# Differential attention: 64-column strips on the tensor engine in place of 32-column strips, values in the key ring, doubled token tiles

## The chip, the cores and the metric

One core of one Trainium2 chip runs the whole kernel. The metric is the device time in microseconds (us), the median of several executions. Engines: PE is the tensor engine's matmuls, PEld its weight loads, ACT the scalar engine, DVE the vector engine, POOL the GpSimd engine, SP the engine that issues the transfers.

## The reference, cut to what matters

64 sequences of 64 tokens with 128 features go through two decoder layers, with a layer norm after each of six blocks. The change touches one of the six, the differential self-attention of the second layer (16 heads of width 64, two attentions per head, causal):

```python
s1 = einsum('bshd,bthd->bhst', q1, k1) * scale      # and s2 from q2, k2
a1 = softmax(where(causal, s1, -1e30)); a2 = softmax(where(causal, s2, -1e30))
o  = einsum('bhst,bthd->bshd', a1, v1) - lam * einsum('bhst,bthd->bshd', a2, v2)
x  = layernorm(x + (o.reshape(B, S, h * dh) * (1 - 0.8)) @ Wo)
```

The blocks before it are two 16-head attentions and a feed-forward block; after it come a latent cross-attention and a mixture of eight experts.

## The kernel before, in words

`differential_attention_phase` works on 32 pairs of sequences (128 tokens, the 128 partitions). The 16 heads are done in two halves `d = 0, 1` of 8 heads; `n = 2 * i + d` counts the halves, 64 in all. Query and key weights are multiplied together beforehand (`w_score`), so a head's scores need only the tokens `xT` and one product of it, `keys`. Each engine has its program written out by hand in a function `pair(i)`, called for 34 values of `i` (a pipeline: keys and scores of pair `i`, mixes and values of pair `i - 1`, the normalisation of pair `i - 2`); the middle pairs run in a hardware loop (`pairs`). Order between engines is kept by counting semaphores (`wait_ge`, and `wait`, which takes counts that may be absent).

PE's program for one half `n` is, in this order:

- `key_bank(n, d, 0)` and `key_bank(n, d, 1)` (line 1493): each fills one PSUM bank of `ring` (two banks, used in turn) with four products of `w_score` and `xT`. Every product is written as four matmuls, one for each strip of 32 weight columns (`strips`), whose result lands on 32 partitions.
- `mixes(n - 2, d)` (lines 1507 and 1510): the tokens (`x_rep`, 32 rows of weights by 128 columns, four row strips) mixed by the transposed probabilities (`probT`), into the four banks `ps_mix`. ACT (line 1644) and DVE (line 1737) then copy these banks to `mix`.
- `key_bank(n, d, 2)` and `key_bank(n, d, 3)`. ACT copies each key bank to `keys` (line 1618).
- `values(n - 2, d)` (line 1523): `mix` times the value weights `wv`, again in strips of 32 columns, into the first bank of `ps_mix`; ACT copies it to `oT` (line 1657).
- `scores(n)`: `xT` times `keys`. Its eight matmuls (lines 1534 and 1539) have 32 weight columns each, because each of four quarters of the tokens has its own keys; then the causal mask is added by matmuls of `identb` in `strips` (lines 1544 and 1548).
- for `d = 1` also `transpose_x(i + 1)` (line 1485) and the output product `oT` times `wo` (line 1591), both in `strips`.

A float32 matmul is two instructions on PE (two passes), a bf16 one is one; so a key bank is 4 products x 4 strips x 2 = 32 instructions, and a row of the trace with x64 for line 1493 is two banks. SP's `load_rep` (line 1445) fetches `x_rep` for pair `i` after the mixes of pair `i - 1` are done (`mix_done`, 2i), as there is one buffer.

Of the kernel before, what the change touches and what calls it, by code (L numbers as in the profile page):

```python
# [26 lines left out]
ACT = mybir.ActivationFunctionType  # L27
AX = mybir.AxisListType

P = 128  # L30
B, S, D = 64, 64, 128
NPAIR = B * S // P
# [13 lines left out]
def wait(eng, sem, count):  # L46

    if not isinstance(count, int) or count > 0:
        eng.wait_ge(sem, count)
# [1297 lines left out]
def differential_attention_phase(core, ctx, x_in, x_out, cat_out, ctx_in, early, inputs, ffn, latent):  # L1347
# [9 lines left out]
    with ExitStack() as own:  # L1357
        def sb(name, shape, dt=F32):
            return core.sb(f"diff_{name}", shape, dt, ctx)

        def sem(name):
            return core.sem(f"diff_{name}", own)
# [6 lines left out]
        latent.scratch(ctx)  # L1369
        tri = sb("tri", [P, L], BF16)  # L1370
        x_res = sb("x_res", [P, D])
        x_rep = sb("x_rep", [P, 2, D])
        xT = sb("xT", [P, P])
        keys = sb("keys", [P, 2, HS, P])
        prob, probT = sb("prob", [P, 2, WIDE]), sb("probT", [P, 2, WIDE])
# [10 lines left out]

        gb_loaded, x_loaded, ctx_loaded, res_loaded = (inputs.gb_loaded, inputs.x_loaded, inputs.ctx_loaded,
                                                       sem("res_loaded"))
        rep_loaded = sem("rep_loaded")
        y_stored, lat_stored, ctx_stored = latent.y_stored, latent.lat_stored, latent.ctx_stored  # L1390
        tri_done = sem("tri_done")
        xt_done, xT_ready = sem("xt_done"), sem("xT_ready")
# [11 lines left out]
        rstd_done = [sem(f"rstd_done{n}") for n in range(3)]  # L1404
        block = own.enter_context(nc.Block())

        strips = [slice(32 * n, 32 * (n + 1)) for n in range(4)]

        def pairs(eng, pair, between=None):

            for i in range(4):
                pair(i)
                if between:
                    between(i)
            with eng.Fori(4, NPAIR - 2) as i:
                pair(i)
            for i in range(NPAIR - 2, NPAIR + 2):
                pair(i)
                if between:
                    between(i)  # L1420

# [11 lines left out]
        @block.sync  # L1433
        def _(sp):
            def store_cat(i, at, tile, sem_):
                for b in range(2):
                    sp.dma_start(cat_out[bass.ds(2 * i + b, 1), at:at + S, :].rearrange("o p d -> p (o d)"),
                                 tile[b * S:(b + 1) * S, :]).then_inc(sem_, 16)

            def load_rep(i):  # L1440
                for b in range(2):
                    src = x_in[bass.ds(i, 1), b * S:(b + 1) * S, :].rearrange("o (th p) d -> p (o th) d", p=L)
                    for qi in range(2):
                        at = (2 * b + qi) * L
                        sp.dma_start(x_rep[at:at + L, :, :], src).then_inc(rep_loaded, 16)

            def pair(i):
                if more(i):
                    sp.wait_ge(xt_done, i + 1)
                    sp.dma_start(x_t[:, :], rows(x_in, i + 1)).then_inc(x_loaded, 16)  # L1450
                if have(i, 1):
                    wait(sp, z_done, i - 1)
                    sp.dma_start(x_res[:, :], rows(x_in, i - 1)).then_inc(res_loaded, 16)
                if have(i):

                    wait(sp, mix_done, 2 * i)
                    load_rep(i)
                    sp.wait_ge(ctx_done, i + 1)
                    store_cat(i, 0, ctx_n, ctx_stored)
                    if more(i):  # L1460
                        sp.dma_start(ctx_t[:, :], rows(ctx_in, i + 1)).then_inc(ctx_loaded, 16)
                if have(i, 2):
                    sp.wait_ge(y_done, i - 1)
                    sp.dma_start(rows(x_out, i - 2), y[:, :]).then_inc(y_stored, 16)
                if have(i, 2) and more(i - 2):
                    sp.wait_ge(lat_done, i - 1)
                    store_cat(i - 2, S, lat, lat_stored)

            def feed_forward_stored(i):
                if i == 0:  # L1470
                    for par in range(2):
                        sp.wait_ge(ffn.stored[par], 16 * (ffn.NG // 2))

            ffn.sync(sp, drain=True)
            pairs(sp, pair, lambda i: (feed_forward_stored(i), latent.sync(sp, i)))

        @block.tensor
        def _(pe):
# [16 lines left out]
                                                start=True, stop=True)  # L1495
                last.then_inc(k_done, 1)

            def mixes(n, d):

                pe.wait_ge(pT_done, n + 1)  # L1500
                wait(pe, mix_act, 2 * n)
                wait(pe, mix_dve, 2 * n)

                wait(pe, o_copied, n)
                for q in range(4):
                    at = slice(L * q, L * (q + 1))
                    nc.tensor.matmul(ps_mix[q][:, :], x_rep[at, 0, :], probT[at, d, 0:2 * LO], start=True, stop=False)
                for q in range(4):
                    at = slice(L * q, L * (q + 1))
                    last = nc.tensor.matmul(ps_mix[q][:, LO:2 * LO], x_rep[at, 1, :], probT[at, d, 2 * LO:WIDE],  # L1510
                                            start=False, stop=True)
                last.then_inc(mix_done, 1)

            def values(n, d):

                pe.wait_ge(mix_act, 2 * (n + 1))
                pe.wait_ge(mix_dve, 2 * (n + 1))
                for t in range(4):
                    for att in range(2):
                        for at in strips:  # L1520
                            par = at.start // HD1
                            tokens = mix[:, att:4 - att:3 - 2 * att, 2 * t + par, :, :].rearrange("p f b l -> p b f l")
                            last = nc.tensor.matmul(  # L1523
                                ps_mix[0][at, t * P:(t + 1) * P].rearrange("p (b f l) -> p b f l", b=2, f=2),
                                wv[att][:, 4 * d + t, at], tokens, start=(att == 0), stop=(att == 1))
                last.then_inc(o_done, 1)

            def scores(n):
# [20 lines left out]
                                            start=False, stop=True)  # L1549
                last.then_inc(s_done, 1)  # L1550

            def pair(i):
                for d in range(2):
                    n = 2 * i + d
                    if have(i):
                        if d == 0:
                            pe.wait_ge(xT_ready, i + 1)
                            key_bank(n, d, 0, k_copied, 4 * n)

                            key_bank(n, d, 1, z_done, i - 1)  # L1560
                        else:
                            key_bank(n, d, 0, k_copied, 4 * n)
                            key_bank(n, d, 1, k_copied, 4 * n)
                    if have(i, 1):
                        pe.wait_ge(rep_loaded, 64 * i)
                        mixes(n - 2, d)
                    if isinstance(i, int) and i == NPAIR:
                        if d == 0:

                            pe.wait_ge(sub_done, 4 * NPAIR)  # L1570
                        latent.transposes(pe, (0, 1) if d == 0 else (4, 5))
                    if have(i):
                        key_bank(n, d, 2, k_copied, 4 * n + 1)
                        key_bank(n, d, 3, k_copied, 4 * n + 2)
                    if have(i, 1):
                        values(n - 2, d)
                    if isinstance(i, int) and i == NPAIR and d == 0:
                        latent.transposes(pe, (2, 3))
                    if have(i):
                        if d == 0:  # L1580
                            pe.wait_ge(tri_done, 4)
                            pe.wait_ge(ffn.z_done, ffn.NG)
                        scores(n)
                    if d == 1 and more(i):
                        transpose_x(i + 1)
                    if d == 1 and have(i, 1):

                        pe.wait_ge(o_copied, 2 * i)
                        for t in range(HS):
                            for at in strips:  # L1590
                                last = nc.tensor.matmul(ring[1][at, 0:D], oT[:, t // 4, t % 4, at], wo[:, t, :],
                                                        start=(t == 0), stop=(t == HS - 1))
                        last.then_inc(wo_done, 1)
# [12 lines left out]
        def _(act):  # L1606
# [17 lines left out]
                cols = prob[:, d, LO:WIDE] if part == 0 else prob[:, d, 0:LO]  # L1624
                nc.scalar.activation(cols, cols, ACT.Exp).then_inc(exp_done, 1)

            def pair(i):
                for d in range(2):
                    n = 2 * i + d
                    done = have(i, 1) if d == 0 else have(i)  # L1630
# [21 lines left out]
                    if have(i, 1):  # L1652

                        act.wait_ge(o_done, n - 1)
                        if d == 0:
                            wait(act, wo_done, i - 1)
                        nc.scalar.activation(oT[:, d, :, :].rearrange("p t e -> p (t e)"), ps_mix[0][:, :], ACT.Copy)\
                            .then_inc(o_copied, 1)
                    if isinstance(i, int) and i == NPAIR and d == 0:
                        latent.copies(act, (2, 3))  # L1660
# [9 lines left out]
        def _(dve):  # L1670
# [39 lines left out]
                dve.wait_ge(sum_done, 2 * n + 2)  # L1710
                nc.vector.reciprocal(inv_sum[:, d, :, :], row_sum[:, d, :, :]).then_inc(inv_done, 1)  # L1711

            def pair(i):
                for d in range(2):
                    n = 2 * i + d
                    done = have(i, 1) if d == 0 else have(i)
# [74 lines left out]
        def _(pool):  # L1791
# [22 lines left out]
                                        inv_sum[:, d, 1, :, None].to_broadcast([P, HS, L]), ALU.mult)\  # L1814
                    .then_inc(p_done, 1)

            def pair(i):
                for d in range(2):
                    n = 2 * i + d
                    if have(i, 1) if d == 0 else have(i):  # L1820
# [808 lines left out]
```

## Time and profile before

| | |
|---|---|
| median of three runs | 1610.88 us (1610.17 to 1611.63) |
| the profiled execution's own time | 1610.17 us |
| its span in the trace | 1608.4 us |
| granted clock of PE, mean of the span | 0.992 |
| differential attention in the span | about 392 to 1002 us |
| PE busy, whole span | 1545.9 us (96%) |
| DVE, ACT, POOL busy | 1224.0, 915.4, 676.8 us |

Times are those of the hardware profiler in one execution; a span leaves out what lies before the first and behind the last instruction, 1.8 us here. A matmul's start is recorded, its end is modelled, so the distance between starts of neighbouring groups of instructions tells how fast PE goes. In a row of the timeline the first number is the start in us from the span's start, the second the time from the first start to the last end of the merged instructions, and `xN` their count. Behind the names stand the shapes: `128*32 128x128` is a weight tile of 128 rows and 32 columns, with 128 columns streamed past it.

### The profile page before, as it was taken

What the parts mean: (1) busy time and instruction counts of PE and PEld (TensorE: products, weight loads), DVE (VectorE), ACT (ScalarE), POOL (GpSimd) and SP (SyncE); (2) the same over time, 40 slices, a digit from 0 to 9 for tenths busy, and PEclk for the clock granted to TensorE, in tenths of its full rate; (3) what the DMA queues carried; (4) which work ended last, traced back from release to release, by engine and by line L of the source; (5) the groups of instructions that cost most, each with busy time, mean ns of one, the idle gap of its engine ahead of it and who ended that gap; (6) DMA issues with size and microseconds to landing.
All of it is one profiled execution on the core that took longest, in us unless ns stands there. A gap on an engine that the chain in (4) does not pass through costs nothing. (4 is left out here: it accounts for less than half of the span.)

```text
span 1608.4 us, 72839 instructions
## 1 busy us (share of the span) xinstructions
PE 1545.9 (96%) x28420; PEld 1316.6 (82%) x28420; DVE 1224.0 (76%) x3513; ACT 915.4 (57%) x2620; POOL 676.8 (42%) x1068
## 2 busy tenths in 40 slices
PE   7999999999999999999999999999999999999795
PEld 5887788787778888888788787799999999999664
DVE  6889888677777777777777776578888888888664
ACT  5777777643545545554554554566666666666251
POOL 3666656511333333333333333234444444444345
PEclk9999999999999999999999999999999999999998
DMA  3214312111131100111110011121212212122231
GB/s 102 72 46 114 80 54 57 48 54 46 51 73 31 29 26 26 28 27 28 31 29 26 26 30 29 42 60 48 64 48 59 62 44 64 48 59 60 82 114 35
DMA packets 157669, 82.55 MB, mean 51 GB/s; under 512 B 17641, under 2 KB 153115, under 8 KB 157568
## 3 DMA queue, kind: packets, MB, share of 16 engines
q1 hardware_dynamic: 154800, 77.68, 18.0%
q0 software_dynamic: 2048, 3.15, 0.6%
q8 instruction: 68, 1.11, 0.3%
q10 hardware_dynamic: 720, 0.33, 0.1%
q14 instruction: 33, 0.27, 0.1%
HBM read 61.03 MB, written 21.27 MB: 51 GB/s over the span
## 5 line engine op out<-in xcount | busy, mean ns | idle before, releaser
L1493 PE MATMUL bank<-diff_xT,diff_w_score 128*32 128x128 f32 x8192 | 249.1, 273 | 1.7 <-DVE diff_z L1723 0.9
L1493 PEld LDWEIGHTS bank<-diff_xT,diff_w_score 128*32 128x32 f32 x8192 | 219.2, 110 | 25.0 <-issue 19.2
L1618 ACT ACTIVATE diff_keys<-bank 128x512 f32<-128x512 f32 x256 | 152.3, 595 | 148.6 <-PE bank L1493 148.4
L2097 ACT ACTIVATE lat_prob<-bank,lat_neg_max 128x128 f32<-128x128 f32 x512 | 181.1, 367 | 94.5 <-DVE lat_neg_max L2252 93.7
L1808 POOL TENSOR_TENSOR diff_prob<-diff_prob,diff_inv_sum 128x512 f32<-128x512 f32 x64 | 67.0, 1047 | 337.9 <-DVE diff_inv_sum L1711 337.9
L2314 POOL TENSOR_TENSOR lat_prob<-lat_prob,lat_inv_sum 128x512 f32<-128x512 f32 x128 | 133.4, 1042 | 146.3 <-DVE lat_inv_sum L2234 145.4
L2020 PE MATMUL bank<-lat_catT,lat_query 128*128 128x128 f32 x1024 | 139.2, 279 | 2.3 <-ACT lat_query L2108 2.1
L1988 PE MATMUL bank<-lat_catT,lat_w_score 128*128 128x128 f32 x1024 | 137.9, 278 | 3.1 <-issue 2.5
L2008 PE MATMUL bank<-lat_w_vo,lat_ctxT 128*128 128x128 f32 x1024 | 130.3, 275 | 1.1 <-ACT lat_ctxT L2120 1.1
L1988 PEld LDWEIGHTS bank<-lat_catT,lat_w_score 128*128 128x128 f32 x1024 | 124.4, 192 | 4.8 <-issue 3.8
L2020 PEld LDWEIGHTS bank<-lat_catT,lat_query 128*128 128x128 f32 x1024 | 124.4, 192 | 4.7 <-ACT lat_query L2108 3.7
L2008 PEld LDWEIGHTS bank<-lat_w_vo,lat_ctxT 128*128 128x128 f32 x1024 | 122.1, 192 | 1.3 <-ACT lat_ctxT L2120 1.3
L1998 PE MATMUL bank<-lat_probT,lat_c_rep 32*128 32x256 f32 x2048 | 119.5, 380 | 2.4 <-DVE lat_z L2222 2.4
L1998 PEld LDWEIGHTS bank<-lat_probT,lat_c_rep 32*128 32x128 f32 x2048 | 102.0, 185 | 11.0 <-issue 2.6
L2108 ACT ACTIVATE lat_query<-bank 128x512 f32<-128x512 f32 x128 | 76.9, 600 | 56.5 <-PE bank L1988 56.3
L599 POOL TENSOR_TENSOR low_k_diag<-low_kT,low_head_of 128x512 f32<-128x512 f32 x64 | 66.5, 1039 | 98.3 <-ACT low_kT L463 98.3
L2228 DVE STREAM_TRANSPOSE lat_probT<-lat_prob 128x512 f32<-128x512 f32 x128 | 90.8, 709 | 21.1 <-POOL lat_prob L2314 13.7
L1771 DVE STREAM_TRANSPOSE diff_probT<-diff_prob 128x768 f32<-128x768 f32 x64 | 62.6, 979 | 56.3 <-POOL diff_prob L1812 54.7
L2097 ACT ACTIVATION_READ_ACCUMULATOR lat_prob<-bank,lat_neg_max 128x1 f32 x512 | 104.7, 205 | 0.0
L1523 PE MATMUL bank<-diff_mix,diff_raw_qkv 128*32 128x128 f32 x2048 | 103.1, 273 | 1.0 <-DVE diff_mix L1737 1.0
L1523 PE MATMUL bank<-diff_mix,diff_wv 128*32 128x128 f32 x2048 | 103.1, 273 | 0.0
L1737 DVE COPY diff_mix<-bank 128x512 f32<-128x512 f32 x128 | 82.5, 686 | 19.1 <-PE bank L1510 18.9
(274 smaller groups left out, 3688.4 us busy)
## 6 DMA issues: line engine op xcount, KB each, us to landing
lat_c_rep<-cat SPq DMA_DIRECT2D x128, 128.0 KB
stage<-low_y SPq DMA_DIRECT2D x64, 64.0 KB, 1.6
diff_x_rep<-stage SPq DMA_DIRECT2D x128, 32.0 KB, 1.7
lat_c_t<-cat SPq DMA_DIRECT2D x32, 128.0 KB, 2.2
exp_w<-in_L_ffn_w_dram SPq DMA_DIRECT2D x16, 256.0 KB, 3.0
expert_rows<-latw_zeros SPq DMA_DIRECT2D x4, 548.0 KB, 6.5
exp_rows<-expert_rows SPq DMA_DIRECT2D x8, 274.0 KB, 3.6
low_x_t<-in_x_dram SPq DMA_DIRECT2D x32, 64.0 KB, 1.9
```

The source lines that it names most:

```text
L1493: last = nc.tensor.matmul(ring[(k + d) % 2][at, j * P:(j + 1) * P], w_score[:, H1 * (k // 2) + HS * d + 4 * (k % 2) + j, at], xT[:, :], st ...
L1523: last = nc.tensor.matmul(ps_mix[0][at, t * P:(t + 1) * P].rearrange("p (b f l) -> p b f l", b=2, f=2), wv[att][:, 4 * d + t, at], tokens, ...
L1618: nc.scalar.activation(keys[:, k // 2, 4 * (k % 2):4 * (k % 2) + 4, :].rearrange("p h t -> p (h t)"), ring[(k + d) % 2][:, :], ACT.Copy).t ...
L1737: nc.vector.tensor_copy(mix[:, q % 2::2, :, q // 2, :], ps_mix[q][:, :].rearrange("p (f h l) -> p f h l", f=2, h=HS))\
L1988: last = nc.tensor.matmul(ps_g[:, h * P:(h + 1) * P].rearrange("p (b s) -> p b s", b=2), w_score[:, 4 * c + h, :], catT[:, par, :, S:T], s ...
L1998: last = nc.tensor.matmul(ps_c[r][:, 256 * b:256 * (b + 1)].rearrange("p (c h s) -> p c h s", c=4, h=2), c_rep[at, b, tq, :], moving, star ...
L2008: last = nc.tensor.matmul(ps_o, ctxT[:, 2 * m + odd, :, :].rearrange("p b s -> p (b s)"), w_vo[:, odd, m, :], start=(n == 0), stop=(n == 15))
L2020: last = nc.tensor.matmul(ps[:, m * T:(m + 1) * T], query[:, c % 2, b, 2 * hp:2 * hp + 2, :].rearrange("p h s -> p (h s)"), catT[:, par, b ...
L2097: last = nc.scalar.activation(prob[:, q, m, :], ps_s[q][:, m * T:(m + 1) * T], ACT.Exp, bias=neg_max[:, q, m:m + 1], accum_out=row_sum[:, ...
L2108: nc.scalar.activation(query[:, c % 2, :, :, :], ps_g[:, :].rearrange("p (h b s) -> p b h s", h=4, b=2), ACT.Copy)\
L2228: nc.vector.transpose(probT[:, par if c > 1 else 1 - par, (c + 2) % 4, :, :] .rearrange("p m t -> p (m t)"), prob[:, q, :, :].rearrange("p ...
L2314: nc.gpsimd.tensor_tensor(prob[:, q, :, :], prob[:, q, :, :], inv_sum[:, q, :, None].to_broadcast([P, 4, T]), ALU.mult)\
```

## The change

- `strips` becomes two strips of 64 columns. That halves the instructions of `transpose_x`, `key_bank`, the mask part of `scores` and the output product; `values` gets the same form written out. The eight score matmuls keep 32 columns, the mixes keep 32 rows by 128 columns.
- `values(n - 2, d)` writes to `ring[d]` instead of `ps_mix[0]`. It therefore waits for the copy of the key bank 2 (`k_copied`, 4n + 3), and `key_bank(n, 1, 1)` waits for the copy of the values before (`o_copied`); `mixes` no longer waits for `o_copied`.
- `x_rep` gets two buffers with a semaphore each, and SP loads it one pair earlier. For that, the loop runs over two pairs per turn.

```diff
-        x_rep = sb("x_rep", [P, 2, D])
+        x_rep = sb("x_rep", [P, 2, 2, D])
-        strips = [slice(32 * n, 32 * (n + 1)) for n in range(4)]
+        strips = [slice(64 * n, 64 * (n + 1)) for n in range(2)]
-            with eng.Fori(4, NPAIR - 2) as i:
-                pair(i)
+            with eng.Fori(2, NPAIR // 2 - 1) as k:
+                pair(2 * k, 0)
+                pair(2 * k + 1, 1)
...
-                    wait(sp, mix_done, 2 * i)
-                    load_rep(i)
+                    wait(sp, mix_done, 2 * (i - 1))
+                    load_rep(i, par)
...
             def mixes(n, d, par):
-                wait(pe, o_copied, n)
...
             def values(n, d):
-                        for at in strips:
-                            par = at.start // HD1
+                        for par in range(2):
+                            w = wv[att][:, 4 * d + t, par * HD1:(par + 1) * HD1]
...
                             last = nc.tensor.matmul(
-                                ps_mix[0][at, t * P:(t + 1) * P].rearrange("p (b f l) -> p b f l", b=2, f=2),
-                                wv[att][:, 4 * d + t, at], tokens, start=(att == 0), stop=(att == 1))
+                                ring[d][par * HD1:(par + 1) * HD1, t * P:(t + 1) * P]
+                                .rearrange("p (b f l) -> p b f l", b=2, f=2),
+                                w, tokens, start=(att == 0), stop=(att == 1))
...
                             key_bank(n, d, 0, k_copied, 4 * n)
-                            key_bank(n, d, 1, k_copied, 4 * n)
+                            key_bank(n, d, 1, o_copied, n - 2)
...
-                        pe.wait_ge(rep_loaded, 64 * i)
-                        mixes(n - 2, d)
+                        pe.wait_ge(rep_loaded[1 - par], 32 * (i + par) if isinstance(i, int) else 32 * i + 32 * par)
+                        mixes(n - 2, d, 1 - par)
...
                     if have(i, 1):
+                        if have(i):
+                            pe.wait_ge(k_copied, 4 * n + 3)
+                        else:
+                            wait(pe, o_copied, n - 3)
                         values(n - 2, d)
...
-                        nc.scalar.activation(oT[:, d, :, :].rearrange("p t e -> p (t e)"), ps_mix[0][:, :], ACT.Copy)\
+                        nc.scalar.activation(oT[:, d, :, :].rearrange("p t e -> p (t e)"), ring[d][:, :], ACT.Copy)\
```

## Rows read from the trace of the kernel before

**Rows 1.** The page: busy time by engine, and PE's granted clock in 40 slices.

```profile
PE 1545.9 (96%) x28420; PEld 1316.6 (82%) x28420; DVE 1224.0 (76%) x3513; ACT 915.4 (57%) x2620; POOL 676.8 (42%) x1068
...
PEclk9999999999999999999999999999999999999998
```

**Rows 2.** Busy time by engine (instructions), granted clock, DMA, in one stretch.

```profile
800.00:900.00 100.00, 100.00 (x2877) 81.19 (x2871) 74.09 (x176) 52.20 (x103) 33.40 (x56) 1.00 0.11 30
```

**Rows 3.** PE's waits, 386 to 1005 us: total us, times, longest; first and last of seven.

```profile
PE bank L1534 <- ACT diff_keys L1618: 1.5, 2, 0.8
...
PE bank L1507 <- issue: 0.4, 1, 0.4
```

**Rows 4.** Timeline of PE from 700 us: d = 1, then d = 0.

```profile
700.00 1.95 PE L1493 MATMUL bank<-diff_xT,diff_w_score 128*32 128x128 f32 x64
...
701.77 0.40 PE L1523 MATMUL bank<-diff_mix,diff_raw_qkv 128*32 128x128 f32 x8
...
703.52 1.04 PE L1534 MATMUL bank<-diff_keys,diff_xT 128*32 128x512 f32 x8
...
704.38 0.61 PE L1539 MATMUL bank<-diff_keys,diff_xT 128*32 128x256 f32 x8
...
704.81 0.29 PE L1544 MATMUL bank<-diff_tri,identb 128*32 128x256 bf16 x4
...
705.03 0.40 PE L1485 MATMUL bank<-ident,diff_x_t 128*32 128x128 f32 x8
...
705.25 1.93 PE L1591 MATMUL bank<-diff_raw_o,diff_oT 128*32 128x128 f32 x64
...
706.99 1.93 PE L1493 MATMUL bank<-diff_xT,diff_w_score 128*32 128x128 f32 x64
...
708.85 1.14 PE L1507 MATMUL bank<-diff_probT,diff_x_rep 32*128 32x512 f32 x8
...
709.82 0.61 PE L1510 MATMUL bank<-diff_probT,diff_x_rep 32*128 32x256 f32 x8
...
710.36 1.95 PE L1493 MATMUL bank<-diff_xT,diff_w_score 128*32 128x128 f32 x64
...
718.74 1.96 PE L1493 MATMUL bank<-diff_xT,diff_w_score 128*32 128x128 f32 x64
```

**Rows 5.** Timeline of the first layer, 251 to 254 us: other shapes of weight tile.

```profile
251.75 0.66 PE L414 MATMUL bank<-low_wv,low_xT 128*64 128x128 f32 x8
...
252.24 1.06 PE L428 MATMUL bank<-low_v_blk,low_probT 128*64 128x18 f32 x32
...
253.25 0.69 PE L342 MATMUL bank<-low_k_diag,low_qT 32*64 32x256 f32 x16
...
253.88 0.29 PE L353 MATMUL bank<-low_mask_right,low_mask_left 32*128 32x128 bf16 x8
...
254.10 0.44 PE L379 MATMUL bank<-ident,low_x_t 128*128 128x128 f32 x2
```

**Rows 6.** Timeline: ACT's copies ahead of values, and PE starting behind ACT.

```profile
396.38 0.60 ACT L1618 ACTIVATE diff_keys<-bank 128x512 f32<-128x512 f32 x1 [0.28 <-PE bank L1493]
...
397.13 1.07 PE L1534 MATMUL bank<-diff_keys,diff_xT 128*32 128x512 f32 x8 [0.81 <-ACT diff_keys L1618]
...
405.23 0.28 ACT L1611 ACTIVATE diff_xT<-bank 128x128 f32<-128x128 f32 x1 [2.05 <-PE bank L1485]
...
405.56 1.95 PE L1493 MATMUL bank<-diff_xT,diff_w_score 128*32 128x128 f32 x64 [0.40 <-ACT diff_xT L1611]
...
701.15 0.60 ACT L1618 ACTIVATE diff_keys<-bank 128x512 f32<-128x512 f32 x1
...
701.67 0.24 PEld L1523 LDWEIGHTS bank<-diff_mix,diff_raw_qkv 128*32 128x32 f32 x8
...
711.54 0.60 ACT L1618 ACTIVATE diff_keys<-bank 128x512 f32<-128x512 f32 x1
```

**Rows 7.** The DMA queue's waits, 440 to 980 us: total us, times, longest.

```profile
SPq L1445 <- PE bank L1510: 217.9, 28, 8.0
```

More of the change, by code:

```diff
@@ L1388, in differential_attention_phase @@
                                                        sem("res_loaded"))
-        rep_loaded = sem("rep_loaded")
+        rep_loaded = [sem(f"rep_loaded{p}") for p in range(2)]
         y_stored, lat_stored, ctx_stored = latent.y_stored, latent.lat_stored, latent.ctx_stored
@@ L1405, in differential_attention_phase @@
         block = own.enter_context(nc.Block())
-        strips = [slice(32 * n, 32 * (n + 1)) for n in range(4)]
+        strips = [slice(64 * n, 64 * (n + 1)) for n in range(2)]
         def pairs(eng, pair, between=None):
             for i in range(4):
-                pair(i)
+                pair(i, i % 2)
                 if between:
                     between(i)
-            with eng.Fori(4, NPAIR - 2) as i:
-                pair(i)
+            with eng.Fori(2, NPAIR // 2 - 1) as k:
+                pair(2 * k, 0)
+                pair(2 * k + 1, 1)
             for i in range(NPAIR - 2, NPAIR + 2):
-                pair(i)
+                pair(i, i % 2)
                 if between:
@@ L1438, in store_cat, with load_rep @@
                                  tile[b * S:(b + 1) * S, :]).then_inc(sem_, 16)
-            def load_rep(i):
+            def load_rep(i, par):
                 for b in range(2):
@@ L1444, in load_rep, with pair @@
                         at = (2 * b + qi) * L
-                        sp.dma_start(x_rep[at:at + L, :, :], src).then_inc(rep_loaded, 16)
-            def pair(i):
+                        sp.dma_start(x_rep[at:at + L, par, :, :], src).then_inc(rep_loaded[par], 16)
+            def pair(i, par):
                 if more(i):
@@ L1496, in key_bank, with mixes @@
                 last.then_inc(k_done, 1)
-            def mixes(n, d):
+            def mixes(n, d, par):
                 pe.wait_ge(pT_done, n + 1)
@@ L1502, in mixes @@
                 wait(pe, mix_dve, 2 * n)
-                wait(pe, o_copied, n)
                 for q in range(4):
                     at = slice(L * q, L * (q + 1))
-                    nc.tensor.matmul(ps_mix[q][:, :], x_rep[at, 0, :], probT[at, d, 0:2 * LO], start=True, stop=False)
+                    nc.tensor.matmul(ps_mix[q][:, :], x_rep[at, par, 0, :], probT[at, d, 0:2 * LO], start=True, stop=False)
                 for q in range(4):
                     at = slice(L * q, L * (q + 1))
-                    last = nc.tensor.matmul(ps_mix[q][:, LO:2 * LO], x_rep[at, 1, :], probT[at, d, 2 * LO:WIDE],
+                    last = nc.tensor.matmul(ps_mix[q][:, LO:2 * LO], x_rep[at, par, 1, :], probT[at, d, 2 * LO:WIDE],
                                             start=False, stop=True)
@@ L1550, in scores, with pair @@
                 last.then_inc(s_done, 1)
-            def pair(i):
+            def pair(i, par):
                 for d in range(2):
@@ L1625, in exps, with pair @@
                 nc.scalar.activation(cols, cols, ACT.Exp).then_inc(exp_done, 1)
-            def pair(i):
+            def pair(i, par):
                 for d in range(2):
@@ L1711, in sums_low, with pair @@
                 nc.vector.reciprocal(inv_sum[:, d, :, :], row_sum[:, d, :, :]).then_inc(inv_done, 1)
-            def pair(i):
+            def pair(i, par):
                 for d in range(2):
@@ L1815, in normalize, with pair @@
                     .then_inc(p_done, 1)
-            def pair(i):
+            def pair(i, par):
                 for d in range(2):
```

## The prediction

> **What bounds the kernel now.** I read the page first [rows 1]: PE is busy 96% of the span, the next engine, DVE, 76%, and its granted clock is at its upper level nearly throughout. Then the busy times of the stretch that the change touches [rows 2]: in 100 us of it PE is busy 100.00 us at a clock of 1.00, DVE 74.09, ACT 52.20. Then PE's waits over the whole phase [rows 3]: seven kinds, the largest 1.5 us in total, the smallest 0.4, so under 7 us in 610. PE is the bound, and it is fed.
>
> A busy PE may still lose time between instructions, so the question is what sets the distance from block to block. That is read from the timeline [rows 4], always start to start. The output product, 64 instructions or 16 groups of four strips, takes 706.99 - 705.25 = 1.74 us, 0.109 us a group. The transposes, two groups, take 0.22: again 0.109 a group, as do the two groups of the mask (704.81 to 705.03). The four strips of a group run side by side; a group costs 0.109 us, however it is cut. The score block with 512 streamed columns takes 704.38 - 703.52 = 0.86 and that with 256 takes 0.43.
>
> The same sizes are streamed in the mixes, and there the blocks take more: 709.82 - 708.85 = 0.97 for 512 columns and 710.36 - 709.82 = 0.54 for 256. The two key banks ahead of the mixes take 708.85 - 706.99 = 1.86 against 1.74, and the two behind 701.77 - 700.00 = 1.77. Around the mixes the weight tile's shape changes, from 128*32 to 32*128 and back. I read this as about 0.11 us lost at each change of shape (the last group ends before the next shape starts), and then a first load of weights that nothing hides: 0.11 for 128 columns (0.97 - 0.86), 0.03 for 32 columns (1.77 - 1.74). From 700.00 to 718.74 a pair takes 18.74 us without a wait.
>
> **The change, part by part.**
>
> *Half the instructions.* Per pair 64 groups of keys, 32 of values, 16 of the output product, 2 of transposes and 4 of masks stay as many groups, of two strips instead of four. The nearest row for two strips of 64 is in the first layer [rows 5]: eight instructions, four groups with the same 128 streamed columns, take 252.24 - 251.75 = 0.49 us; four times 0.109 is 0.435, and the rest, 0.055, I take for the first load of 64 columns. So a group costs what it did: 0. The bound from below is 0.063 us a group, the pace of line 428 (16 groups of two, 18 streamed columns, 253.25 - 252.24 = 1.01), which shows what two loads and two short matmuls cost; I take 0.109, because line 414 streams the same columns as here.
>
> *Two new changes of shape per half.* Scores keep 32 columns, and everything around them now has 64. So each of the 64 `scores(n)` is entered by a change from 128*64 to 128*32, and its mask begins with one back to 128*64. Before, values, scores and mask shared one shape, and the row blocks show no loss there (0.86 and 0.43 are the streaming alone). Nothing covers this: PE is the bound. The profile has no change between these two shapes. The nearest is line 342 to line 353 [rows 5], where only the columns change, from 32*64 to 32*128: 16 instructions, two passes of 256 columns, take 253.88 - 253.25 = 0.63 where 0.43 is streamed; less the first load of 64 columns, 0.055, it leaves 0.14. So a change of columns alone costs there as well. I take 0.11, the value around the mixes, whose 128*32 shape is one of the two here. Bounds: 0 if a change between column strips over all 128 rows needs no pause, 0.14 by line 342. With the first load: into the scores 0.11 + 0.03 = 0.14; into the mask 0.11 + 0.03 = 0.14 (64 columns, but bf16, between 0 and 0.055). Together 64 x 0.28 = 17.9 us; bounds 64 x 0.22 = 14.1 and 64 x (0.17 + 0.195) = 23.4.
>
> The Trainium skill ("TensorEngine Tiling (Array Packing)", Key Properties) says that a change of tiling mode, not of tile alone, drains the engine, and lists 128x64 and 128x32 as two modes. By that rule every scores pays twice; without it this term would be 0 and the sum 1616. The rows around the mixes agree with it, and no row here shows just this pair of modes.
>
> *The return from the mixes* now loads 64 columns first, not 32: 0.055 - 0.03 = 0.025, 62 times with key banks behind it, 1.6 us; bound 0.
>
> *The new wait of values.* It waits for the copy of key bank 2. ACT makes that copy right behind its two copies of the mixes: it ends 701.15 + 0.60 = 701.75, which is 1.75 us behind the key banks' start, and 711.54 + 0.60 = 712.14, which is 1.78 behind [rows 4, 6]. From ACT's end to PE's start it is 405.56 - 405.51 = 0.05 in one place [rows 6]. So values may start at 1.80 to 1.83; PE now arrives at 1.77, and after the longer first load at 1.795. That is 0.02 of standing still on average. Now the load for values starts 0.10 ahead of its matmul (701.67 against 701.77); behind a wait that ends last both start together, so a first load of 64 columns is in the open, 0.055. I take 0.07, 62 times: 4.3 us. Bound below 0 (the load is hidden after all), above 0.06 of standing still + 0.10 of extra latency (the other start behind ACT: 397.13 - 396.98 = 0.15) + 0.055 = 0.215, or 13.3 us. Queued behind it on PE are the scores, and behind these DVE's maximum; DVE has a quarter of its time free [rows 2].
>
> *Waits removed or moved, at nothing.* `mixes` without `o_copied`: PE does not wait there now; values' copy is long done, and the removal gives 0. `key_bank(n, 1, 1)` on `o_copied`: ACT copies the values right behind values, a whole scores block and a key bank before PE asks. If that cover were gone it would cost what the copy takes, 0.6. The earlier load of `x_rep`: SP stands 217.9 us in its wait for the mixes [rows 7], but no row of PE's waits names that load, so the four transfers per pair land early already; sooner is 0. They now go ahead of the stores in SP's queue by eight microseconds; DMA is 11% busy [rows 2], so 0. The loop over two pairs: at the present loop's seam (706.99, output product to keys) the pace is 0.109 as elsewhere, so fewer seams give 0.
>
> **The sum** against the profiled execution's own time: 1610.17 + 17.9 + 1.6 + 4.3 = 1634.0. The runs' median is 0.7 higher, well inside what follows. This case alone: from 1610.2 + 14.1 = 1624.3 to 1610.2 + 23.4 + 1.6 + 13.3 = 1648.5.
>
> **The rivals.**
>
> *No pause between column strips.* If 128*64 and 128*32 can follow each other without one, only 1.6 + 4.3 remain: 1616. For it: rows and columns both change around the mixes, and it may be the rows that cost. Against: line 342 to 353.
>
> *Faster: PE is paced by instructions.* If the 0.109 us of a group were four times 0.027 us of handling rather than 128 streamed columns, two strips would go faster. For it: the instructions halve, from 536 matmuls a pair to 300. Against: line 414 has half as many per group and the same 0.109, and the mask streams 256 columns in one pass in 0.109, as much as each pass of 128 float32 columns. 118 groups x 32 pairs = 3776; to reach the old time a group must lose 23.8 / 3776 = 0.0063 us. At 0.100 us it would be 1634 - 34 = 1600. The Trainium skill (the same page, Instruction Overhead) gives each matmul some 60 cycles of overhead, by which fewer and wider matmuls would win; line 414 against the output product does not bear it out.
>
> *Nothing measurable.* No pause, and the load for values hidden: 1610 to 1613.
>
> *The new wait holds longer.* Values stand 0.2 us a time for ACT's copy: up to 1648. For it: ACT's chain has no gap at all between the copies; against: 0.05 us is the usual step from ACT.
>
> **How the numbers follow.** Forecast 1634 with 0.60; no pause, 1616, 0.15; faster, 1600, 0.10; nothing, 0.08; longer wait, 1648, 0.07. The range 1613 to 1646 takes in the first two and the near part of the last: about 0.8. A measurement of this kernel tells 0.2%, 3.2 us, from no change: faster 0.10, same 0.08, slower 0.82.
>
> **What would show it.** In the timeline of the changed kernel: scores' first block starts about 0.22 us behind the last group of values instead of 0.11, and its mask the same; two key banks (now x32) still take 1.74 us; PEld shows idle time ahead of the scores and the mask that it does not show now; values' loads start together with their matmuls, behind ACT's copy; a pair takes about 18.74 + 0.74 = 19.5 us. I am wrong if a group of two strips is faster than 0.105 us, if scores follow values at 0.11, or if PE's waits on ACT come to over 15 us.

## The result, and the profile after

The changed kernel takes 1639.76 us (median of four runs, 1637.36 to 1641.42), the kernel before 1611.26: a ratio of 1.0172 (95% interval 1.0152 to 1.0193), some 28 us slower. The forecast was 1634 in a range of 1613 to 1646. The changed kernel's profiled execution has a span of 1636.4 us against 1608.4, 28.0 more.

The page of the changed kernel, busy time by engine, and the same stretch of 100 us as in [rows 2]:

```profile
PE 1569.4 (96%) x20868; PEld 1310.7 (80%) x20868; DVE 1227.7 (75%) x3513; ACT 913.4 (56%) x2620; POOL 676.4 (41%) x1068
```

```profile
800.00:900.00 100.00, 99.68 (x1538) 76.80 (x1538) 70.80 (x167) 49.15 (x97) 33.26 (x55) 1.00 0.10 28
```

A quarter of PE's matmul instructions is gone (28420 to 20868), and PE is busy longer than before. PE still shows 99.68 us of 100 busy: time lost between groups hides below the modelled ends of the matmuls. PE's waits over the phase are as small as in [rows 3], and none of them names ACT's copy of a key bank ahead of values or ACT's copy of the values ahead of a key bank. The loss shows in the weight loads' idle time (PEld, 386 to 1035 us: total us, times, longest):

```profile
PEld bank L1539 <- issue: 38.3, 128, 0.3
...
PEld bank L1544 <- issue: 26.3, 64, 0.4
...
PEld bank L1534 <- issue: 11.6, 63, 1.0
...
PEld bank L1522 <- issue: 8.6, 28, 0.7
```

Two rows stand out that belong to the new changes of shape: the mask (line 1544, 64 times) and the scores (line 1534, 63 times). A third, values (line 1522), comes 28 times: about once for each pair in the middle, not twice. The kernel before (386 to 1005 us) has as much as the changed one ahead of line 1539 (38.2 us), no such row for its mask or its values, and this one for the scores:

```profile
PEld bank L1534 <- issue: 1.0, 1, 1.0
```

The timeline of PE answers to [rows 4]; first the half d = 0, then d = 1, start to start:

```profile
721.45 1.91 PE L1494 MATMUL bank<-diff_xT,diff_w_score 128*64 128x128 f32 x32
723.29 1.14 PE L1506 MATMUL bank<-diff_probT,diff_x_rep 32*128 32x512 f32 x8
...
724.79 1.97 PE L1494 MATMUL bank<-diff_xT,diff_w_score 128*64 128x128 f32 x32
726.82 0.44 PE L1522 MATMUL bank<-diff_mix,diff_raw_qkv 128*64 128x128 f32 x4
...
728.72 1.06 PE L1534 MATMUL bank<-diff_keys,diff_xT 128*32 128x512 f32 x8
729.60 0.61 PE L1539 MATMUL bank<-diff_keys,diff_xT 128*32 128x256 f32 x8
730.15 0.30 PE L1544 MATMUL bank<-diff_tri,identb 128*64 128x256 bf16 x2
...
730.39 1.91 PE L1494 MATMUL bank<-diff_xT,diff_w_score 128*64 128x128 f32 x32
732.23 1.14 PE L1506 MATMUL bank<-diff_probT,diff_x_rep 32*128 32x512 f32 x8
...
733.74 1.97 PE L1494 MATMUL bank<-diff_xT,diff_w_score 128*64 128x128 f32 x32
735.53 0.43 PE L1522 MATMUL bank<-diff_mix,diff_raw_qkv 128*64 128x128 f32 x4
...
737.42 1.06 PE L1534 MATMUL bank<-diff_keys,diff_xT 128*32 128x512 f32 x8
...
739.31 1.91 PE L1596 MATMUL bank<-diff_raw_o,diff_oT 128*64 128x128 f32 x32
741.06 1.91 PE L1494 MATMUL bank<-diff_xT,diff_w_score 128*64 128x128 f32 x32
```

The kernel before reaches values in its half d = 0 here, 1.77 us behind the 710.36 of [rows 4]:

```profile
712.13 0.40 PE L1523 MATMUL bank<-diff_mix,diff_raw_qkv 128*32 128x128 f32 x8
```

A pair takes 741.06 - 721.45 = 19.61 us instead of 18.74: 0.87 more, where the forecast had 0.74. The blocks say where it is:

| block, start to start | before | after |
|---|---|---|
| output product (16 groups) | 1.74 | 1.75 |
| two key banks ahead of the mixes | 1.86 | 1.84 |
| two key banks behind them, until values | 1.77 | 2.03 (d = 0), 1.79 (d = 1) |
| values, until scores | 1.75 | 1.90 (d = 0), 1.89 (d = 1) |
| scores, high | 0.86 | 0.88 |
| scores, low, until the mask | 0.43 | 0.55 |
| mask | 0.22 | 0.24 |

The groups are as fast as they were (1.75 for 16). Per half, 0.15 us is new ahead of the scores and 0.12 ahead of the mask, and for d = 0 another 0.26 ahead of values.

### The profile page after: what moved, and what is told of

Same layout as the page of the kernel before. It is cut to its first block and busy times, and to the rows that moved or that the text cites. A ratio compares the mean times of both kernels' runs of the same rounds, so it can differ in the third digit from the quotient of the medians.

```text
span 1636.4 us, 57553 instructions
## 1 busy us (share of the span) xinstructions
PE 1569.4 (96%) x20868; PEld 1310.7 (80%) x20868; DVE 1227.7 (75%) x3513; ACT 913.4 (56%) x2620; POOL 676.4 (41%) x1068
## 3 DMA queue, kind: packets, MB, share of 16 engines
q0 software_dynamic: 2048, 3.15, 0.6%
## 5 line engine op out<-in xcount | busy, mean ns | idle before, releaser
L1494 PE MATMUL bank<-diff_xT,diff_w_score 128*64 128x128 f32 x4096 | 248.8, 274 | 0.9 <-ACT diff_xT L1616 0.7
L1494 PEld LDWEIGHTS bank<-diff_xT,diff_w_score 128*64 128x64 f32 x4096 | 224.1, 137 | 22.8 <-issue 20.2
L1522 PE MATMUL bank<-diff_mix,diff_raw_qkv 128*64 128x128 f32 x1024 | 104.9, 278 | 2.6 <-DVE diff_mix L1742 1.0
L2233 DVE STREAM_TRANSPOSE lat_probT<-lat_prob 128x512 f32<-128x512 f32 x128 | 90.8, 709 | 19.5 <-POOL lat_prob L2319 12.0
L1522 PE MATMUL bank<-diff_mix,diff_wv 128*64 128x128 f32 x1024 | 102.7, 273 | 0.0
```

What stands on the lines that cost most here:

```text
L1494: last = nc.tensor.matmul(ring[(k + d) % 2][at, j * P:(j + 1) * P], w_score[:, H1 * (k // 2) + HS * d + 4 * (k % 2) + j, at], xT[:, :], st ...
L1522: last = nc.tensor.matmul(ring[d][par * HD1:(par + 1) * HD1, t * P:(t + 1) * P] .rearrange("p (b f l) -> p b f l", b=2, f=2), w, tokens, s ...
L2233: nc.vector.transpose(probT[:, par if c > 1 else 1 - par, (c + 2) % 4, :, :] .rearrange("p m t -> p (m t)"), prob[:, q, :, :].rearrange("p ...
```

## The experiments

Each ratio is against the kernel before, with its 95% interval; a ratio of 1.0100 is 16.1 us.

**Strips of 64 alone.** The kernel before with one line changed (`values` follows, as it takes its strips from it):

```diff
-        strips = [slice(32 * n, 32 * (n + 1)) for n in range(4)]
+        strips = [slice(64 * n, 64 * (n + 1)) for n in range(2)]
```

> The kernel before with strips of 64 columns for keys, values, mask, transposes and output product, and nothing else: values still go to ps_mix[0], no new wait, one token buffer. My theory (a pause at each change between 128*64 and 128*32, 128 of them, plus first loads of 64 columns in the open): the trace of the changed kernel shows 0.15 us between values and scores, 0.12 between scores and mask and 0.02 twice for first loads, so about 0.29 a half, 64 times, 18.6 us: 1630 us, with scores starting about 1.9 us behind values. Rival (the loss of the changed kernel is its new wait on ACT and the ring): within 3 us of 1611.

Measured: 1629.12 us, ratio 1.0104 (1.0087 to 1.0121), 16.8 us slower. So the strips by themselves carry 60% of the loss, with no new wait. The timeline of this kernel (half d = 0):

```profile
699.99 1.97 PE L1493 MATMUL bank<-diff_xT,diff_w_score 128*64 128x128 f32 x32
701.78 0.39 PE L1523 MATMUL bank<-diff_mix,diff_raw_qkv 128*64 128x128 f32 x4
...
703.63 1.06 PE L1534 MATMUL bank<-diff_keys,diff_xT 128*32 128x512 f32 x8
704.51 0.61 PE L1539 MATMUL bank<-diff_keys,diff_xT 128*32 128x256 f32 x8
705.06 0.30 PE L1544 MATMUL bank<-diff_tri,identb 128*64 128x256 bf16 x2
```

Values to scores takes 1.85 (before 1.75), the low scores 0.55 (before 0.43), and the key banks reach values after 1.79. My expectation of 1.9 for the first was 0.05 too high: that much of the changed kernel's 1.90 came from values' own first load behind the new wait, which this kernel doesn't have.

**Only the mask in 64 columns.** Everything else keeps 32:

```diff
+        halves = [slice(64 * n, 64 * (n + 1)) for n in range(2)]
...
-                for at in strips:          # both mask loops of scores
+                for at in halves:
```

> The kernel before with only the eight mask matmuls of scores turned into four of 64 columns; all else keeps 32. Only 256 of 28420 matmul instructions are saved, but each scores now has two changes of shape, 128*32 to 128*64 and back. My theory: 64 times (0.11 + 0.02 into the mask, 0.11 + 0.03 out of it) = 17 us: 1628. Rival (what costs is the 64-column form of the many key and value matmuls, not the changes of shape): 1611.

Measured: 1628.62 us, ratio 1.0099 (1.0082 to 1.0116), 16.0 us slower. This kernel has almost all the 32-column instructions of the kernel before (28164 matmul instructions of 28420) and loses as much as the one in which all strips have 64. The rival falls: what costs is the change of shape.

```profile
704.35 0.61 PE L1540 MATMUL bank<-diff_keys,diff_xT 128*32 128x256 f32 x8
704.89 0.30 PE L1545 MATMUL bank<-diff_tri,identb 128*64 128x256 bf16 x2
705.02 0.28 PE L1549 MATMUL bank<-diff_tri,identb 128*64 128x256 bf16 x2
705.23 1.95 PE L1494 MATMUL bank<-diff_xT,diff_w_score 128*32 128x128 f32 x64
```

Into the mask 0.54 instead of 0.43, out of it 0.21 instead of 0.11, and the gap between the two mask groups 0.13 instead of 0.11.

**Twice as many changes, the same matmuls.** The order inside `scores` becomes high scores, high mask, low scores, low mask. Once with the mask in 32 columns, as a control, and once in 64 (`halves` is the list of the experiment above):

```diff
                 for q in range(4):         # high scores
                     ...
+                for at in halves:          # high mask (control: strips)
+                    ...
+                last.then_inc(s_done, 1)
                 for q in range(4):         # low scores
                     ...
-                for at in strips:          # high mask
-                    ...
-                last.then_inc(s_done, 1)
-                for at in strips:          # low mask
+                for at in halves:
```

> Control for the next run: the kernel before with the order inside scores changed to high scores, high mask, low scores, low mask; all in 32 columns, so no change of shape is added. My theory: 1611 to 1613, as the kernel before. Rival (the order itself costs or gains, as DVE gets the high half earlier): more than 3 us off.

> The same order with both masks in 64 columns: four changes of shape in each scores instead of the two of the kernel that has only its mask in 64 columns, with exactly the same matmuls as that one. My theory (a price per change): twice its 16 us, 32 us: 1644. Rival (the price lies in the 64-column matmuls, or is paid once per scores): 1628, as with two changes.

Measured: the control 1612.88 us, ratio 0.9998 (0.9987 to 1.0008), so the order is free; with 64 columns 1643.04 us, ratio 1.0193 (1.0164 to 1.0222), 31.1 us slower. Two changes a half cost 16.0, four cost 31.1, with the same instructions in both: 128 and 256 changes, 0.125 and 0.121 us each. The timeline of the second:

```profile
711.30 1.04 PE L1536 MATMUL bank<-diff_keys,diff_xT 128*32 128x512 f32 x8
712.27 0.30 PE L1540 MATMUL bank<-diff_tri,identb 128*64 128x256 bf16 x2
712.50 0.64 PE L1545 MATMUL bank<-diff_keys,diff_xT 128*32 128x256 f32 x8
713.08 0.30 PE L1549 MATMUL bank<-diff_tri,identb 128*64 128x256 bf16 x2
713.30 1.95 PE L1494 MATMUL bank<-diff_xT,diff_w_score 128*32 128x128 f32 x64
```

0.97, 0.23, 0.58 and 0.22 stand where 0.86, 0.11, 0.43 and 0.11 are the streaming alone: 0.11, 0.12, 0.15 and 0.11 more, one at every change.

**The changed kernel with strips of 32.** Every strip of the changed kernel back to 32, values too:

```diff
-        strips = [slice(64 * n, 64 * (n + 1)) for n in range(2)]
+        strips = [slice(32 * n, 32 * (n + 1)) for n in range(4)]
-                        for par in range(2):
-                            w = wv[att][:, 4 * d + t, par * HD1:(par + 1) * HD1]
+                        for at in strips:
+                            par = at.start // HD1
...
-                                w, tokens, start=(att == 0), stop=(att == 1))
+                                wv[att][:, 4 * d + t, at], tokens, start=(att == 0), stop=(att == 1))
```

> The changed kernel with every strip back at 32 columns (values too), but with values in the ring, the new waits, two token buffers and the loop over two pairs. My theory: only the wait of values on ACT's copy is left, about 0.25 us a pair for d = 0 in the loop and 0.03 to 0.06 for d = 1: 8 us, 1619 us. Rival (the strips carry nothing, all is the wait and the ring): 1636 to 1640. Rival (the pauses are all of it, the wait is hidden): 1611.

Measured: 1681.98 us, ratio 1.0436 (1.0415 to 1.0457), 70 us slower. Neither my theory nor the two rivals had this. The trace shows a hole once in two pairs: PE stands from the end of the output product to the next key bank, and then runs slowly. Busy time of this kernel in three stretches (PE, PEld, DVE, ACT, POOL, granted clock, DMA, GB/s), and its instruction queue on the page:

```profile
714.96:716.96 2.00, 1.93 (x72) 1.66 (x64) 1.86 (x4) 0.28 (x1) 0.89 (x3) 1.00 0.07 16
716.96:720.24 3.28, 0.00 (x1) 0.01 (x1) 0.37 (x2) 0.00 (x0) 0.00 (x0) 0.94 0.26 65
720.24:723.58 3.34, 3.34 (x64) 2.92 (x64) 0.02 (x1) 1.12 (x2) 0.00 (x0) 0.54 0.23 64
```

```profile
q8 instruction: 192, 3.15, 0.8%
```

For 3.28 us PE, ACT and POOL do nothing and DVE works 0.37 us; then the granted clock is 0.54, near its 1.2 GHz level, and two key banks take 3.34 us instead of 1.86. The instruction queue has 192 packets; the kernel before has 68 and the changed one 57. So I formed a new theory: the turn of the loop is now two pairs, and with 32-column strips its 2144 instructions on PE (2 pairs x 536 matmuls, and as many weight loads) have to be fetched anew each turn. Two kernels test it.

**The loop and the token buffers alone,** in 32 columns, with the load of the tokens one pair earlier as in the change:

```diff
-        x_rep = sb("x_rep", [P, 2, D])
+        x_rep = sb("x_rep", [P, 2, 2, D])
-            with eng.Fori(4, NPAIR - 2) as i:
-                pair(i)
+            with eng.Fori(2, NPAIR // 2 - 1) as k:
+                pair(2 * k, 0)
+                pair(2 * k + 1, 1)
...
```

> The kernel before with only the two token buffers and the loop over two pairs; 32-column strips, values in ps_mix[0]. My theory for the 70 us of the changed kernel with 32-column strips: a loop turn of two pairs has 2144 matmul and load instructions on PE, they don't stay at hand from turn to turn, and each turn stands 3.3 us for its instructions and then runs at the lower clock for 3.3 us, 4.9 us in all, 13 times: 63 us, 1674, with some 124 more packets in the instruction queue. Rival (the stall comes from the ring's waits together with the loop): 1611.

Measured: 1676.46 us, ratio 1.0391 (1.0367 to 1.0415), 63 us slower. PE's waits of this kernel (total, times, longest), its stretches around the start of one turn, the mixes behind them, and its instruction queue from 500 to 900 us (packets, MB, share):

```profile
PE bank L1494 <- issue: 40.2, 12, 3.8
```

```profile
717.49:720.71 3.22, 0.01 (x1) 0.00 (x1) 0.45 (x2) 0.00 (x0) 0.00 (x0) 1.00 0.27 67
720.71:723.70 2.99, 2.99 (x65) 2.60 (x66) 0.28 (x1) 1.11 (x2) 0.00 (x0) 0.61 0.22 60
```

```profile
723.69 1.67 PE L1508 MATMUL bank<-diff_probT,diff_x_rep 32*128 32x512 f32 x8
725.19 0.60 PE L1511 MATMUL bank<-diff_probT,diff_x_rep 32*128 32x256 f32 x8
```

```profile
q8 instruction: 93, 1.52, 1.5%
```

The long turn does it, without the ring. 40.2 us are the holes themselves, 12 in 13 turns. Behind this one two key banks take 2.99 us instead of 1.86, at a clock of 0.61, and the first part of the mixes 1.50 instead of 0.97: 1.66 us more. Twelve times that is 20 us, an estimate from this one turn, so most of the other 23 is the lower clock: in the 3.37 us behind a hole it is 0.50 to 0.68 at eleven of the twelve, and 1.00 at one. In the same 400 us the kernel before moves no packet in its instruction queue, and this one 93. But only one of a turn's packets falls into the hole, so fetching is the likely cause, and what PE waits for within the 3.2 us is not shown.

**The same loop with strips of 64** (the edit above plus the line of the first experiment):

> The kernel before with 64-column strips, two token buffers and the loop over two pairs; values still in ps_mix[0]; 1200 matmul and load instructions a turn on PE. My theory: as the kernel with 64-column strips alone, 1629, no stall at the turn, so the halved instruction count is what lets the loop hold two pairs, and the earlier load of the tokens is worth nothing. Rival (the earlier load is worth something): 2 us or more under it.

Measured: 1630.17 us, ratio 1.0105 (1.0083 to 1.0127): the time of the strips alone (1.0104). There is no hole; its instruction queue has 57 packets in all and one from 500 to 900 us. The loop and the other engines' programs are those of the run above, so it is PE's turn of 2144 instructions against one of 1200 that makes the holes; where between them the limit lies was not tried. The second token buffer and the earlier load of the tokens are worth nothing that these runs can tell.

**Only the values moved to the ring,** with their waits, in 32 columns and with the loop of one pair:

```diff
-                wait(pe, o_copied, n)          # in mixes
...
-                                ps_mix[0][at, t * P:(t + 1) * P]...
+                                ring[d][at, t * P:(t + 1) * P]...
...
-                            key_bank(n, d, 1, k_copied, 4 * n)
+                            key_bank(n, d, 1, o_copied, n - 2)
...
+                        if have(i):
+                            pe.wait_ge(k_copied, 4 * n + 3)
+                        else:
+                            wait(pe, o_copied, n - 3)
                         values(n - 2, d)
```

> The kernel before with only the values moved: into ring[d], with the waits that go with it; 32-column strips, one token buffer, the loop over one pair. It repeats what the changed kernel with 32-column strips was to show, without the long loop. My theory: 0.26 us for d = 0 and up to 0.06 for d = 1 a pair: 8 us, 1619. Rival (the wait is hidden with 32-column strips): 1611. Rival (the 70 us of the changed kernel with 32-column strips came from the ring, not from the loop): 1680.

Measured: 1621.69 us, ratio 1.0062 (1.0040 to 1.0084), 10.0 us slower, and no hole. In its timeline, d = 1 and then d = 0:

```profile
705.16 1.95 PE L1493 MATMUL bank<-diff_xT,diff_w_score 128*32 128x128 f32 x64
706.96 0.43 PE L1522 MATMUL bank<-diff_mix,diff_raw_qkv 128*32 128x128 f32 x8
...
715.56 1.96 PE L1493 MATMUL bank<-diff_xT,diff_w_score 128*32 128x128 f32 x64
717.60 0.42 PE L1522 MATMUL bank<-diff_mix,diff_raw_qkv 128*32 128x128 f32 x8
```

1.80 us from key banks to values for d = 1 and 2.04 for d = 0, where the kernel before has 1.77 for both. The changed kernel has 1.79 and 2.03, so the new wait costs as much with either width of strip.

**The late wait last.** The changed kernel, with `k_copied` behind the other two waits of `values`:

```diff
-                            pe.wait_ge(k_copied, 4 * n + 3)
-            def values(n, d):
+            def values(n, d, i):
                 pe.wait_ge(mix_act, 2 * (n + 1))
                 pe.wait_ge(mix_dve, 2 * (n + 1))
+                if have(i):
+                    pe.wait_ge(k_copied, 4 * (n + 2) + 3)
...
```

> The changed kernel with the wait of values on k_copied put behind its two waits on mix_act and mix_dve instead of ahead of them. Same counts, same work. In the changed kernel d = 0 stands 0.26 us longer between the key banks and values than before, d = 1 only 0.02, though ACT's copy ends at the same distance in both. My theory: behind the wait that ends last, PE's sequencer still has a register computation and a second wait to go through in d = 0 of the loop; with the late wait last these are done while it waits: both halves then at about 1.80 us, 26 x 0.23 = 6 us less, 1634. Rival (d = 0 waits for something else, a bank or a copy): as the changed kernel, 1640.

Measured: 1632.59 us, ratio 1.0132 (1.0111 to 1.0153), against 1.0172 for the changed kernel: 6.4 us less. The two intervals just touch, so the size is rough; the traces show the same thing. In the changed kernel ACT's copy for d = 0 ends at 725.98 + 0.61 = 726.59, and values start at 726.82. Between them stand a register computation of PE (line 1515) and its wait on `mix_dve` (line 1516):

```profile
725.98 0.61 ACT L1623 ACTIVATE diff_keys<-bank 128x512 f32<-128x512 f32 x1
```

```profile
L1515 PEldq ALU_OP  x1: 36/36/36, 726.6 to 726.6; - x1
L1516 PEldq EVENT_SEMAPHORE  x1: 51/51/51, 726.7 to 726.7; - x1
```

For d = 1 the copy ends at 734.88 + 0.60 = 735.48 and values start at 735.53. No register computation stands there, and the same wait is recorded at 735.2, ahead of the copy's end:

```profile
734.88 0.60 ACT L1623 ACTIVATE diff_keys<-bank 128x512 f32<-128x512 f32 x1
```

```profile
L1516 PEldq EVENT_SEMAPHORE  x1: 51/51/51, 735.2 to 735.2; - x1
```

The computation is the count of `mix_act`, worked out once a pair in the loop:

```profile
L1515 PEldq ALU_OP  x26: 36/36/36, 471.6 to 962.0; - x26
```

With the late wait last, in d = 0:

```profile
739.84 1.97 PE L1494 MATMUL bank<-diff_xT,diff_w_score 128*64 128x128 f32 x32
741.02 0.61 ACT L1623 ACTIVATE diff_keys<-bank 128x512 f32<-128x512 f32 x1
741.68 0.44 PE L1526 MATMUL bank<-diff_mix,diff_raw_qkv 128*64 128x128 f32 x4
```

Values start 1.84 us behind the key banks instead of 2.03, 0.05 behind the copy's end (741.63); 26 times 0.19 is 4.9 us. In d = 1 they start at 1.80 (1.79 in the changed kernel). The computation and the wait on `mix_dve` were moved together, so their shares of the 0.19 are not told apart. The rival, another bank or copy that d = 0 waits for, falls, since every count awaited is the same.

## Why the prediction was right, and which term was mis-sized

- *PE is the bound and no instruction count paces it.* Right. 16 groups take 1.75 us with half the instructions, 1.74 before. The rival "faster" falls: a quarter fewer matmul instructions gave no time back.
- *Two changes of shape per half.* Right in mechanism and size. Forecast 17.9 us; measured 16.8 (14.0 to 19.5) for all strips and 16.0 (13.2 to 18.7) for the mask alone. The 16.8 holds the next term too, so 19.5 of the forecast stand against it. In the timeline of the kernel with strips alone a half has 0.26 for them (0.10 into the scores, 0.12 into the mask, 0.02 in the high scores and in the mask), times 64 = 16.6. The Trainium skill ("TensorEngine Tiling (Array Packing)", Key Properties) says that a change of tiling mode drains the engine. The kernels with two and four changes agree with it: each change between these two modes costs 0.12 us.
- *The return from the mixes.* Right in sign, with nothing left on balance: +0.02 behind them (1.79 against 1.77) and -0.02 ahead of them (1.84 against 1.86). Forecast 1.6 us, measured about 0.
- *The new wait of values* is the term that was mis-sized: forecast 4.3 us, measured 10.0 (6.4 to 13.5) alone. ACT's copy ended near where I had put it (1.80 and 1.74 behind the key banks, against 1.78 and 1.75), and d = 1 came at 1.79 to 1.80 as worked out. The first load in the open, forecast at 0.055, shows as 0.05 between values and scores (1.90 against 1.85). But I had taken the 0.05 us from ACT's end to PE's start for both halves. In d = 0 of the loop a register computation and a further wait stand between the satisfied wait and the first load: 0.23 us, and values start at 2.03 instead of 1.83. With the late wait put last the term is what I had forecast: 1.84 and 1.80 in the timeline, and 1.0132 against 1.0104, 4.5 us. The bound for this term (13.3) had room for what was measured.
- *Waits removed or moved, at nothing.* The kernel with loop and strips of 64 bears out the earlier token load, as it runs like the strips alone. It leaves the two waits on `o_copied` as they were; for them only the changed kernel's trace speaks. There the key banks ahead of the mixes take 1.84 us in both halves, with the moved wait (d = 1) and without it (d = 0), and no wait of PE names values' copy ahead of them. Right too that the loop gives nothing. But its reason was incomplete: I priced the seams and not the length of a turn. With 32-column strips that length costs 63 us. The halved instruction count, which I had at zero, avoids this in the changed kernel, and nothing else here came of it.
- *The sum* came close in part by luck. By the ratio the changed kernel loses 27.7 us (24.5 to 31.1; 28.5 by the medians), and 16.8 for the strips and 10.0 for the ring give 26.8, so the two account for it within the noise. The forecast had 23.8: 19.5 for the strips and the return, 2.7 too much, and 4.3 for the wait, 5.7 too little. The two errors partly cancel.

No kernel here beats the one before. The second token buffer has nothing to hide, so the short turn with 32-column strips stays the better one.

## What to carry to other kernels

Count the changes of weight-tile shape in PE's order, not the instructions alone: in this kernel, where PE streams 128 columns or more without a pause, column strips side by side cost the same in two or in four (0.109 us a group), and each change of strip width costs 0.12 us that a busy share does not show. When a wait in a hardware loop can be the late one, put it last, so that the register work for the others is done under it. Before a loop body is doubled, look at its instruction count on the fullest engine and at the packets of the instruction queue.

## What the runs showed of the hardware that I had not expected

- A turn of 2144 matmul and load instructions on PE stood 3.1 to 3.8 us at 12 of its 13 turns; a turn of 1072 (the kernel before) or of 1200 (two pairs of 64-column strips) did not. The instruction queue moved 3.15 MB instead of 1.11, 93 packets from 500 to 900 us against none and one.
- Such a hole costs more than itself: behind 3.28 us without work on PE the granted clock was 0.54 for the next 3.34 us, and two key banks took 3.34 us instead of 1.86.
- One satisfied wait followed by a register computation of 36 ns and a further wait of 51 ns delayed PE's next load: values started 0.23 us behind ACT's copy, and 0.05 behind it where these two came first.
